# Mixture of experts on one core: units of four blocks, pages sorted by epoch, closing sums inside the expert stage

## The chip, the core and the metric

The kernel runs on one core of a Trainium2 chip. The metric is the device time of one execution, in microseconds.

## The reference, cut to what matters

`x` has 32 x 64 tokens of 256 numbers. Two layers of cross-attention, attention and feed-forward are added to it; the change lies in the last feed-forward, with 160 experts, of which each token takes eight.

```python
def _L1_ffn_ref(hidden_states, router_w, expert_bias, w_gate, w_down, w_gate_shared, w_down_shared):
    x = hidden_states.reshape(-1, 256)              # 2048 tokens
    probs = jax.nn.sigmoid(x @ router_w.T + expert_bias[None, :])
    top_w, top_idx = jax.lax.top_k(probs, 8)
    top_w = 2.5 * top_w / (jnp.sum(top_w, axis=-1, keepdims=True) + 1e-09)
    combine = jnp.zeros((2048, 160)).at[jnp.arange(2048)[:, None], top_idx].set(top_w)
    h1 = jax.nn.silu(jnp.einsum('th,eih->eti', x, w_gate))      # w_gate 160 x 128 x 256
    routed = jnp.einsum('eti,ehi->th', h1 * combine.T[:, :, None], w_down)   # 160 x 256 x 128
    shared = jax.nn.silu(x @ w_gate_shared.T) @ w_down_shared.T
    return routed + shared
```

## The kernel before

The program first computes two layers (cross-attention, attention, feed-forward each) on one core. The last feed-forward is the mixture of experts, and all that the change touches belongs to it. The 2048 tokens are 16 tiles of 128; a token and one of its eight experts make a pair, 16,384 pairs in all. A *page* holds 64 rows of one expert.

**Routing (`phase2`).** Tile by tile, VectorE finds the eight experts of each token and gives each pair a row: the rows of one expert fill pages, and a page that is not full is filled further by the next tiles. `count_pages` (L727) counts on VectorE, for each page number, what is needed to name its expert later. GpSimd scatters the token rows into `xs_d` in HBM, page by page (L722). The work of this phase is ordered by a planner that takes the `yield` numbers as due times. After the last tile `order_pages` (L739) sorts the at most 416 pages by expert on VectorE and TensorE (a page's key is its owner times 512 plus its number) and writes two tables: the owner of each place, and the page's number. The places are dealt to 32 *slots* with 13 *turns* each; slot s takes 13 successive places of the sorted list. Where a slot's next page has the same expert as its last one, 1000 is added to the owner, and the bounds check of the weight load then skips it: the slot keeps its weights.

**Expert stage (`experts`, L888).** A *double* is four pages, two blocks of 128 rows; 104 doubles m = 0 to 103 take the slots in turn, eight doubles per turn. So weights lie in 8 sets of 4 buffers of 256 KB (`DEEP = 8`). Each double goes through:
- `load` (L916): up to four weight loads on SP's queue, for two doubles at a time (`AT_ONCE = 2`), after `down(m - 8)` has freed the buffers;
- `rows_sp`, `rows_act` (L935, L943): four row fetches of 68 KB per double; of every two doubles' eight, three are on SP's queue and five on ScalarE's, six doubles ahead;
- `turn` (L956): four transposes of the fetched rows on TensorE and a copy of 512 columns on VectorE (L966);
- `up` (L968): 16 matmuls on half-height tiles and the silu of 256 columns on ScalarE (L982);
- `flip` (L984): two transposes and a copy of 256 columns on VectorE (L993);
- `down` (L995): eight matmuls, a copy of 512 columns on VectorE (L1008), and two scatters on GpSimd (L1012) that put 128 result rows each into `y_d` in HBM, at the row of the pair.

One step of the main loop issues the row fetches of m + 6, `down(m - 4)`, `flip(m - 3)`, `up(m - 1)`, `turn(m)` and two steps of `weigh` (L1015), which searches the routing weight of each pair on VectorE with two-input operations (L1022). Each engine works through its part of this list in order.

**Closing.** When all scatters have landed, 16 reads of 1 MB bring the eight result rows of each token of a tile into SBUF (L1090), through eight buffers. Ten tiles are summed on VectorE, eight scaled sums of 256 columns each (L1121); five and a half on TensorE by products with diagonal matrices (L1105) that ScalarE makes first (`spread`, L1035). Half of the last tile is summed on VectorE and joined at L1132. Sixteen stores end the program (L1144).

## Time and profile before

| | |
|---|---|
| median of 3 timed runs | 1583.08 us (1569.46 to 1589.88) |
| profiled execution | 1579.37 us, span 1577.9 us, mean granted TensorE clock 0.945 |
| first row of turned rows copied (start of the expert stage) | 1086.1 us |
| last scatter starts | 1522.7 us |
| closing reads issued | 1524.8 us |
| DMA | 179.43 MB, mean 114 GB/s |

The expert stage takes the last third of the span, and the closing about 53 us behind it. In the views below times are microseconds from the start of the span; PE is TensorE, DVE VectorE, ACT ScalarE, POOL GpSimd, SP SyncE; a q behind the name marks the engine's DMA issues. Matmuls are pipelined and their ends are modelled.

### The profile page before, as it was taken

Reading aid. Unit: us, or ns where it says so; the run is one execution under the profiler, and the core shown is the slowest. Engines: PE = TensorE matmul, PEld = TensorE weight load, DVE = VectorE, ACT = ScalarE, POOL = GpSimd, SP = SyncE. Lnnn points to the kernel's source line nnn. Section 1 sums busy time; section 2 is a strip of 40 time slices with the busy share of each in tenths; the row PEclk is TensorE's granted clock in tenths of the full one; section 3 lists DMA queues with packets and bytes.
Section 4 is the critical chain, followed back from the end, with each engine's and each line's share of the span. In section 5 each row is a group of like instructions: output and inputs, shape, how many; then the busy total and the mean of one; then the engine's idle time right before and its main releaser. Section 6 shows DMA issues by size and latency. Waiting matters only on the chain. (4 is left out here: it accounts for less than half of the span.)

```text
span 1577.9 us, 34488 instructions
## 1 busy us (share of the span) xinstructions
PE 1348.3 (85%) x11501; PEld 905.0 (57%) x11501; DVE 980.7 (62%) x2760; ACT 583.1 (37%) x1727; POOL 543.5 (34%) x721
## 2 busy tenths in 40 slices
PE   7999999999987998888888998675877878888756
PEld 4666676666754666566656666463545545555535
DVE  3765666656663578886788877754445554554547
ACT  3544545445443655655555554430000000000031
POOL 1101111011101145555555554551444444444430
PEclk9999999999995999999999999988899999999978
DMA  8523233232300011111111111137655655666548
GB/s 248 171 75 107 72 109 107 74 106 70 111 1 28 15 53 50 53 46 64 58 51 53 50 57 40 58 104 220 196 180 165 193 167 178 193 181 182 153 163 349
DMA packets 122575, 179.43 MB, mean 114 GB/s; under 512 B 23030, under 2 KB 90261, under 8 KB 120481
## 3 DMA queue, kind: packets, MB, share of 16 engines
q1 hardware_dynamic: 55152, 88.46, 18.0%
q10 hardware_dynamic: 51120, 54.10, 11.0%
q0 software_dynamic: 16128, 34.67, 6.2%
q8 instruction: 94, 1.54, 0.4%
q14 instruction: 81, 0.66, 0.1%
HBM read 184.59 MB, written 78.25 MB: 167 GB/s over the span
## 5 line engine op out<-in xcount | busy, mean ns | idle before, releaser
L1012 POOL DMA_INDIRECT y_d<-y,xg x208 | 203.3, 977 | 251.4 <-DVE y L1008 206.5
L982 ACT ACTIVATE ex<-bank 128x256 f32<-128x256 f32 x104 | 39.9, 383 | 402.9 <-PE bank L977 146.5
L966 DVE COPY ex<-bank 128x512 f32<-128x512 f32 x104 | 71.8, 691 | 185.1 <-remote 110.9
L722 POOL DMA_INDIRECT xs_d<-xw,slot_id x128 | 133.0, 1039 | 36.8 <-issue 31.2
L421 ACT ACTIVATE ex<-bank,nmC 128x256 f32<-128x256 f32 x256 | 119.4, 488 | 7.7 <-DVE nmC L415 7.1
L434 PE MATMUL bank<-ident,ex 128*128 128x128 f32 x512 | 81.0, 283 | 25.9 <-DVE pTC L440 12.7
L434 PEld LDWEIGHTS bank<-ident,ex 128*128 128x128 f32 x512 | 57.4, 142 | 72.5 <-issue 30.4
L1008 DVE COPY y<-bank 128x512 f32<-128x512 f32 x104 | 71.7, 690 | 35.5 <-PE bank L1002 15.8
L962 PE MATMUL bank<-ident,xg 128*128 128x128 f32 x416 | 77.7, 316 | 11.0 <-DMA xg<-xs_d 10.4
L415 DVE TENSOR_REDUCE nmC<-bank 128x2 f32<-128x512 f32 x128 | 81.9, 684 | 7.7 <-PE bank L406 7.7
L1406 ACT ACTIVATE sm<-sm,nm 128x256 f32<-128x256 f32 x128 | 63.5, 501 | 15.8 <-DVE nm L1398 15.8
L1298 PE MATMUL bank<-cT,wk0a 128*128 128x512 f32 x128 | 62.1, 609 | 8.0 <-DMA wk0b<-in_wk0b 8.0
L1608 POOL COPY recxB<-recB 128x128 f32<-128x128 f32 x32 | 8.4, 291 | 175.5 <-DVE recB L1603 175.5
L1269 POOL TENSOR_TENSOR stB<-stB,small 128x1 f32<-128x1 f32 x32 | 20.2, 633 | 141.0 <-DVE stB L1266 141.0
L962 PEld LDWEIGHTS bank<-ident,xg 128*128 128x128 f32 x416 | 49.1, 154 | 30.6 <-issue 19.8
L217 ACT COPY vvC<-bank 128x512 f32<-128x512 f32 x32 | 17.2, 589 | 121.5 <-PE bank L212 121.5
L1322 PE MATMUL bank<-wv0a,cT 128*128 128x512 f32 x128 | 60.3, 594 | 0.1
L474 PE MATMUL bank<-pTC,vvC 128*32 128x128 f32 x1024 | 44.8, 276 | 17.6 <-issue 17.5
L406 PE MATMUL bank<-kTC,qxC 32*128 32x256 f32 x512 | 49.6, 425 | 10.4 <-ACT ex L421 10.0
L421 ACT ACTIVATION_READ_ACCUMULATOR ex<-bank,nmC 128x1 f32 x256 | 56.4, 220 | 0.0
L440 ACT COPY pTC<-bank 128x512 f32<-128x512 f32 x80 | 47.8, 635 | 10.3 <-PE bank L434 10.3
L484 DVE TENSOR_TENSOR bothC<-bank,recT 128x512 f32<-128x512 f32 x16 | 11.1, 692 | 64.9 <-PE bank L474 64.9
(385 smaller groups left out, 3441.3 us busy)
## 6 DMA issues: line engine op xcount, KB each, us to landing
xs_d<-zeros ACTq DMA_DIRECT2D x16, 1768.0 KB, 7.1
pTC<-in_wexp SPq DMA_DIRECT2D x104, 256.0 KB
xg<-xs_d ACTq DMA_DIRECT2D x260, 68.0 KB
cT<-in_ctx SPq DMA_DIRECT2D x32, 512.0 KB, 3.8
wh<-in_wexp SPq DMA_DIRECT2D x52, 256.0 KB
cT<-in_wexp SPq DMA_DIRECT2D x52, 256.0 KB
kTC<-in_wexp SPq DMA_DIRECT2D x52, 256.0 KB
vvC<-in_wexp SPq DMA_DIRECT2D x52, 256.0 KB
```

The source lines that it names most:

```text
L406: last = pe.matmul(bank[hp][:, 256 * b:256 * b + 256], qx[z][rows, m, b, :, :].rearrange("p h t -> p (h t)"), kT[z][rows, m, 256 * b:256 * ...
L415: D.done(i, "dve", dve.tensor_reduce(nm[:, u, :], bank[hp][:, :].rearrange("p (b n) -> p b n", b=2), AX.X, ALU.max, negate=True), f"m{u}")
L421: last = act.activation(ex[:, u, 256 * b:256 * b + 256], bank[hp][:, 256 * b:256 * b + 256], ACT.Exp, bias=nm[:, u, b:b + 1], accum_out=su ...
L434: last = pe.transpose(bk[:, q * P:(q + 1) * P], ex[:, u, q * P:(q + 1) * P], ident[:, :])
L722: pool.indirect_dma_start(out=xs_d, out_offset=bass.IndirectOffsetOnAxis(ap=slot_id[z][:, k:k + 1], axis=0), in_=xw[z][:, k, :], in_offset ...
L962: last = pe.transpose(bk[:, (2 * c + g) * P:(2 * c + g + 1) * P], xg[:, m % FETCHED, g, c * P:(c + 1) * P], ident[:, :])
L966: T.done("dve", dve.tensor_copy(xgT[m % HELD], bk[:, :]))
L1008: D.done("dve", dve.tensor_copy(y[:, n, :, :].rearrange("p g n -> p (g n)"), bk[:, :]))
L1012: pool.indirect_dma_start(out=y_d, out_offset=bass.IndirectOffsetOnAxis(ap=who, axis=0), in_=y[:, n, g, :], in_offset=None, bounds_check=l ...
L1298: pe.matmul(bank[m][:, :], wka[:, m * P:(m + 1) * P], cT[z][:, 0, :], start=True, stop=False)
L1322: pe.matmul(bank[q][:, :], cT[z][:, 0, q * P:(q + 1) * P], wva[:, :], start=True, stop=False)
L1406: last = act.activation(sm[:, j, n, :], sm[:, j, n, :], ACT.Exp, bias=nm[:, h:h + 1], scale=-1.0, accum_out=sums[:, h:h + 1])
```

## The change

- **Units.** A unit is two doubles, that is eight pages or four blocks; there are 52, and four sets of eight weight buffers (the buffers' number is unchanged). `turn` and `down` still go double by double; `up` is followed by one silu of 512 columns and `flip` by one copy of 512 columns per unit. In one step of the main loop stand: the row fetches of m + 2, `turn(m)`, `down(m - 2)`, `flip(m - 1)`, `up(m)`, four steps of `weigh` and, late in the stage, early sums. SP's queue carries for each unit three row fetches, then the wait for `down` of the unit four earlier, then up to eight weight loads. SP reads eleven words of the table per unit and ScalarE five.
- **Epochs.** The tiles fall into three epochs: tiles 0 to 7, 8 to 11, 12 to 15. At the end of an epoch the counting adds 256 to the owner (`jump`), so that the sort is by epoch first and by expert within it. The epochs take 9, 2 and 2 turns. A page holds rows of one epoch, and at the start of an epoch's turns a slot's owner is compared with that of the place ahead of it in the list, so an expert's weights are loaded again in each epoch.
- **Closing sums inside the stage.** When the scatters of the first epoch have landed, SP reads tiles 0 to 7, one by one behind the loads of units 41, 42, 43, 45, 46, 48, 49 and 51, into three buffers that the weight search has left free. VectorE does 64 scaled sums straight into `X`, five per step from step 41 on. ScalarE makes 20 diagonals, two per step from step 38 on. Tiles 8 to 11 are read behind that, tiles 12 to 15 after the last scatter. At the end VectorE sums tiles 8, 9, 11, 12, 14 and half of 15, TensorE 10, 13 and half of 15. `WEIGHED` goes from 12 to 9 steps per tile. The first table moves to another buffer.

The diff, cut:

```diff
-DEEP = SLOTS // 4
-AT_ONCE = 2
+DEEP = SLOTS // 8
...
+UNITS = DOUBLES // 2
+SP_WORDS, ACT_WORDS = 11, 5
+EPOCH_KEYS = 256
+EPOCHS = ((8, 9), (4, 2), (4, 2))
...
+        link(dve.memset(jump[:, :], 1.0))
+        dve.memset(jump[:, EXPERTS - 1:EXPERTS], float(EPOCH_KEYS + 1 - EXPERTS)).then_inc(s_set, 1)
...
-            unsure = [c for c in range(CHUNKS) if P * (c + 1) > few and P * c < many]
+            ends_epoch = [sum(tiles for tiles, _ in EPOCHS[:n + 1]) - 1 for n in range(len(EPOCHS))]
+            mark = ones_e if j == TILES - 1 else jump if j in ends_epoch else owner
+            unsure = [c for c in range(CHUNKS) if P * (c + 1) > few and (P * c < many or j in ends_epoch)]
             for n, c in enumerate(unsure):
                 last = dve.scalar_tensor_tensor(out=(late[:, :], spot[:, 0, :])[n % 2], in0=ends[j % 2][:, 1:], scalar=page[:, c:c + 1],
-                                                in1=owner[:, :] if j < TILES - 1 else ones_e[:, :], op0=ALU.is_le, op1=ALU.mult, accum_out=counts[:, c, j:j + 1])
+                                                in1=mark[:, :], op0=ALU.is_le, op1=ALU.mult, accum_out=counts[:, c, j:j + 1])
...
+            dve.wait_ge(s_rows[0], 16 * TOPK * TILES // 2)
+            by_slot = lambda v, at, turns: v[:, at * SLOTS:(at + turns) * SLOTS].rearrange("o (u k t) -> o u k t", u=DEEP, k=8)
             dve.wait_ge(s_pages, 2)
             link(dve.tensor_copy(key, bank[7][0:1, 0:PAGES]))
-            link(dve.tensor_scalar(owners, key, PAGE_BITS, None, ALU.logical_shift_right))
-            link(dve.tensor_tensor(grid(same)[:, :, 1:], grid(owners)[:, :, 1:], grid(owners)[:, :, 0:TURNS - 1], ALU.is_equal))
-            dve.tensor_copy(by_turn(table[0])[:, :, 0:1], grid(owners)[:, :, 0:1])
-            link(dve.scalar_tensor_tensor(out=by_turn(table[0])[:, :, 1:], in0=grid(same)[:, :, 1:], scalar=1000.0, in1=grid(owners)[:, :, 1:],
-                                          op0=ALU.mult, op1=ALU.add))
-            for half in range(2):
-                dve.tensor_scalar(table[1][:, half * BLOCKS:(half + 1) * BLOCKS].rearrange("o (t d) -> o d t", t=TURNS),
-                                  key.rearrange("o (d h t) -> o d h t", h=2, t=TURNS)[:, :, half, :], (1 << PAGE_BITS) - 1, None, ALU.bitwise_and).then_inc(s_table, 1)
+            link(dve.tensor_scalar(owners, key, PAGE_BITS, EPOCH_KEYS - 1, ALU.logical_shift_right, ALU.bitwise_and))
+            link(dve.tensor_tensor(same[:, 1:], owners[:, 1:], owners[:, 0:PAGES - 1], ALU.is_equal))
+            link(dve.scalar_tensor_tensor(out=same[:, 1:], in0=same[:, 1:], scalar=1000.0, in1=owners[:, 1:], op0=ALU.mult, op1=ALU.add))
+            at = 0
+            for _, turns in EPOCHS:
+                units = slice(at * DEEP, (at + turns) * DEEP)
+                to_sp = table[0][:, SP_WORDS * units.start:SP_WORDS * units.stop].rearrange("o (t u k) -> o u k t", u=DEEP, k=SP_WORDS)
+                to_act = table[1][:, ACT_WORDS * units.start:ACT_WORDS * units.stop].rearrange("o (t u k) -> o u k t", u=DEEP, k=ACT_WORDS)
+                own, old, at_rows = (by_slot(v, at, turns) for v in (owners, same, key))
+                dve.tensor_copy(to_sp[:, :, 0:8, 0:1], own[:, :, :, 0:1])
+                dve.tensor_copy(to_sp[:, :, 0:8, 1:], old[:, :, :, 1:])
+                for dst, slots in ((to_sp[:, :, 8:11, :], slice(0, 6, 2)), (to_act[:, :, 0:4, :], slice(1, 8, 2)), (to_act[:, :, 4:5, :], slice(6, 7))):
+                    last = dve.tensor_scalar(dst, at_rows[:, :, slots, :], (1 << PAGE_BITS) - 1, None, ALU.bitwise_and)
+                at += turns
+            last.then_inc(s_table, 1)
...
+def load_weights(nc, a, which, m, w, s_w):
+
+    for k in range(8):
+        nc.sync.dma_start(w[m % DEEP * 8 + k], a["wexp"][bass.ds(which[k], 1)].rearrange("a p n -> (a p) n"),
+                          bounds_check="skip_entire_dma").then_inc(s_w[m % DEEP], 16)
...
     pe, dve, act, pool, sp = nc.tensor, nc.vector, nc.scalar, nc.gpsimd, nc.sync
-    UP, FLIP, DOWN, AHEAD, WEIGHED = 1, 3, 4, 6, 12
-    FETCHED, RESULTS, HELD = 16, 6, 4
+    FLIP, DOWN, AHEAD, WEIGHED = 1, 2, 2, 9
+    FETCHED, RESULTS, HELD = 16, 6, 2
...
+        whole, partial, half_k = (8, 9, 11, 12, 14), (10, 13, TILES - 1), TOPK // 2
+        diagonals = [(t, k) for t in partial for k in range(half_k if t == TILES - 1 else TOPK)]
+        room = flat(xw[1][:, :, :]), bh[:, :]
+        diag = [buf[:, n * P:(n + 1) * P] for buf in room for n in range(buf.shape[1] // P)]
+        by_rows = lambda v: v.rearrange("p (k n) -> p k n", k=TOPK)
+        early = [XN[:, 0:8, :], XN[:, 8:16, :], by_rows(flat(spots[:, :, :])[:, 0:TOPK * DIM])]
...
         def load(m):
-            for n in range(m, m + AT_ONCE):
-                D.wait(sp, "pe", n - DEEP)
-            load_weights(nc, a, table, range(m, m + AT_ONCE), w, s_w)
-
...
+            words = numbers_sp(nc, table, m, 0 if m else 8)
             room_for(sp, m)
-            for g in range(2):
-                fetch(sp, m, g, 0, upper[g])
-            room_for(sp, m + 1)
-            fetch(sp, m + 1, 0, 0, upper[2])
+            for g in range(3):
+                fetch(sp, m, g, 0, words[g - 3])
+            if m:
+                D.wait(sp, "pe", 2 * (m - DEEP) + 1)
+                load_weights(nc, a, words, m, w, s_w)
...
+            words = table[1][0:1, ACT_WORDS * m:ACT_WORDS * m + ACT_WORDS]
+            page = nc.values_load_multi_w_load_instructions(words, engines=[mybir.EngineType.Activation])[1]
+            room_for(act, m)
+            for g in range(4):
+                fetch(act, m, g, 1, page[g])
+            fetch(act, m, 3, 0, page[4])
 
         def turn(m):
-            bk = bank[m % 2]
-            pe.wait_ge(s_g[m % FETCHED], (m // FETCHED + 1) * 64)
-            T.wait(pe, "dve", m - 2)
...
+            pe.wait_ge(s_g[m % (FETCHED // 2)], (m // (FETCHED // 2) + 1) * 128)
+            for d in (2 * m, 2 * m + 1):
+                bk = bank[d % 2]
+                T.wait(pe, "dve", d - 2)
+                for c in range(2):
+                    for g in range(2):
+                        last = pe.transpose(bk[:, (2 * c + g) * P:(2 * c + g + 1) * P], xg[:, d % FETCHED, g, c * P:(c + 1) * P], ident[:, :])
+                T.done("pe", last)
+                T.wait(dve, "pe", d)
+                U.wait(dve, "pe", m - HELD)
+                T.done("dve", dve.tensor_copy(xgT[d % 4], bk[:, :]))
...
-            pe.wait_ge(s_w[m % DEEP], (m // DEEP + 1) * 64)
-            T.wait(pe, "dve", m)
+            pe.wait_ge(s_w[m % DEEP], (m // DEEP + 1) * 128)
+            T.wait(pe, "dve", 2 * m + 1)
             U.wait(pe, "act", m - 2)
-            for g in range(2):
...
+            U.done("act", act.activation(hidden[m % HELD], bk[:, :], ACT.Silu))
...
-            D.wait(dve, "pe", m - HELD)
-            V.done("dve", dve.tensor_copy(h[m % HELD], bk[:, 0:2 * P]))
+            D.wait(dve, "pe", 2 * (m - HELD) + 1)
+            V.done("dve", dve.tensor_copy(h[m % HELD], bk[:, :]))
...
         def spread(n):
             if n == 0:
                 act.wait_ge(s_wts, 1)
-                D.wait(act, "pe", DOUBLES - 1)
-            t, k = diags[n // TOPK], n % TOPK
+            t, k = diagonals[n]
             act.activation(diag[n], ident[:, :], ACT.Copy, scale=wts[:, t, k:k + 1]).then_inc(s_diag, 1)
+
+        def landed(queue, doubles):
+            for n in range(RESULTS):
+                queue.wait_ge(s_y[n], 32 * len(range(n, doubles, RESULTS)))
+
+        def arrived(engine, t):
+            if t < 10:
+                engine.wait_ge(s_early[t % 3], 16 * (t // 3 + 1))
+            elif t < 12:
+                engine.wait_ge(s_final[t - 10], 16)
+            else:
+                engine.wait_ge(s_w[t - 12], TURNS * 128 + 16)
+
+        def read(queue, t, ks=slice(0, TOPK), late=None):
+            into = late or (s_early[t % 3] if t < 10 else s_final[t - 10] if t < 12 else s_w[t - 12])
+            queue.dma_start(g[t][:, ks, :], mine[t][:, ks, :]).then_inc(into, 16)
+
+        def read_early(t):
+            if t == 0:
+                sp.wait_ge(s_wts, 1)
+                landed(sp, EARLY_DOUBLES)
+            if t >= 3:
+                sp.wait_ge(s_added, TOPK * (t - 2))
+            read(sp, t)
+
+        def add_early(n):
+            t, k = divmod(n, TOPK)
+            if n == 0:
+                dve.wait_ge(s_wts, 1)
+            else:
+                dve.wait_ge(s_added, n)
+            if k == 0:
+                arrived(dve, t)
+            dve.scalar_tensor_tensor(out=X[:, t, :], in0=g[t][:, k, :], scalar=wts[:, t, k:k + 1], in1=X[:, t, :],
+                                     op0=ALU.mult, op1=ALU.add).then_inc(s_added, 1)
+
+        mine = y_d.rearrange("(t p k) n -> t p k n", t=TILES, p=P)
+        outs = out.rearrange("(t p) n -> t p n", p=P)
+        turns_done = [sum(turns for _, turns in EPOCHS[:n + 1]) for n in range(len(EPOCHS))]
+        EARLY_TILES, EARLY_DOUBLES, MIDDLE_DOUBLES = EPOCHS[0][0], 2 * DEEP * turns_done[0], 2 * DEEP * turns_done[1]
+        when_read = dict(zip((41, 42, 43, 45, 46, 48, 49, 51), range(EARLY_TILES)))
+        ADD_FROM, ADD_EACH, SPREAD_FROM = 41, 5, 38
 
         for z in range(2):
             sp.wait_ge(s_rows[z], 16 * TOPK * TILES // 2)
             act.wait_ge(s_rows[z], 16 * TOPK * TILES // 2)
         for m in range(AHEAD):
             rows_act(m)
-        rows_sp(0)
...
+        for m in range(UNITS):
...
+            if m in when_read:
+                read_early(when_read[m])
+        for m in range(UNITS + DOWN):
+            if m + AHEAD < UNITS:
                 rows_act(m + AHEAD)
+            if m < UNITS:
+                turn(m)
             if DOWN <= m:
                 down(m - DOWN)
-            if FLIP <= m < DOUBLES + FLIP:
+            if FLIP <= m < UNITS + FLIP:
                 flip(m - FLIP)
-            if UP <= m < DOUBLES + UP:
-                up(m - UP)
-            if m < DOUBLES:
-                turn(m)
-                weigh(2 * m)
-                weigh(2 * m + 1)
...
+        landed(sp, MIDDLE_DOUBLES)
+        for t in (8, 9):
+            sp.wait_ge(s_added, TOPK * (t - 2))
+            read(sp, t)
+        D.wait(sp, "pe", DOUBLES - 2 * DEEP + 1)
+        for t in (10, 11):
+            read(sp, t)
+        for t in range(6):
+            sp.wait_ge(s_added, TOPK * (t + 1))
+            store(sp, t)
         for queue in (sp, act):
...
+            landed(queue, DOUBLES)
+        read(sp, 12)
+        read(act, 13)
+        read(sp, 14)
+        read(act, TILES - 1, slice(0, half_k))
+        read(act, TILES - 1, slice(half_k, TOPK), s_late)
...
-        pairs = [t for t in range(TILES) if sums[t] == "d"]
-        for i in range(0, len(pairs), 2):
+        for i in range(0, len(whole), 2):
```

## Rows read from the trace of the kernel before

**Rows 1.** The page: busy time of each engine, share of the span.
```profile
PE 1348.3 (85%) x11501; PEld 905.0 (57%) x11501; DVE 980.7 (62%) x2760; ACT 583.1 (37%) x1727; POOL 543.5 (34%) x721
```

**Rows 2.** Busy time of each engine by stretch, granted clock, DMA share, GB/s.
```profile
1084.00:1114.00 30.00, 21.10 (x166) 13.57 (x166) 12.05 (x37) 2.30 (x6) 5.90 (x6) 0.78 1.06 291
1120.00:1320.00 200.00, 162.46 (x1452) 101.79 (x1450) 103.29 (x281) 18.03 (x48) 96.06 (x98) 0.91 0.58 174
1320.00:1490.00 170.00, 137.80 (x1228) 88.61 (x1228) 89.01 (x240) 16.10 (x42) 79.44 (x82) 0.91 0.60 176
1498.00:1514.00 16.00, 15.18 (x142) 9.80 (x144) 8.49 (x15) 2.26 (x6) 8.54 (x9) 0.89 0.14 50
1540.00:1560.00 20.00, 13.20 (x50) 10.66 (x49) 15.96 (x40) 2.15 (x7) 0.00 (x0) 0.89 1.02 420
```

**Rows 3.** Copies of turned rows and scatters, the whole span.
```profile
L966 DVE COPY ex<-bank x104: 678/692/693, 1086.1 to 1511.0; 128x512 f32<-128x512 f32 x104
...
L1012 POOL DMA_INDIRECT y_d<-y,xg x208: 966/972/1093, 1099.5 to 1522.7; - x104
```

**Rows 4.** TensorE's timeline around 1396 us (start, duration, work).
```profile
1393.93 1.09 PE L977 MATMUL bank<-wh,ex 128*64 128x128 f32 x16
1394.96 0.66 PE L962 MATMUL bank<-ident,xg 128*128 128x128 f32 x4
1395.54 1.08 PE L1002 MATMUL bank<-pTC,ex 128*64 128x256 f32 x8
1396.56 0.44 PE L989 MATMUL bank<-ident,ex 128*128 128x128 f32 x2
1399.17 0.66 PE L977 MATMUL bank<-wout,ex 128*64 128x128 f32 x8 [2.17 <-issue]
```

**Rows 5.** The same stretch: GpSimd, then ScalarE.
```profile
1392.44 0.97 POOL L1012 DMA_INDIRECT y_d<-y,xg  x1 [2.16 <-DVE y L1008]
...
1396.37 0.97 POOL L1012 DMA_INDIRECT y_d<-y,xg  x1 [0.30 <-issue]
1400.68 0.97 POOL L1012 DMA_INDIRECT y_d<-y,xg  x1 [3.33 <-DVE y L1008]
...
1398.32 0.38 ACT L982 ACTIVATE ex<-bank 128x256 f32<-128x256 f32 x1 [5.87 <-remote]
```

**Rows 6.** Waits of TensorE, then VectorE, 1120 to 1498 us.
```profile
PE bank L977 <- issue: 64.9, 37, 2.6
...
DVE ex L966 <- remote: 104.5, 31, 4.1
```

**Rows 7.** SP's DMA queue from 1072 us on: packets, MB.
```profile
q1 hardware_dynamic: 32928, 57.28, 36.3%
```

**Rows 8.** VectorE's groups by shape, 1120 to 1498 us.
```profile
L1022 DVE SCALAR_TENSOR_TENSOR junk<-spots,tops,XN 128x160 f32<-128x160 f32 x116 | 39.7, 380 | 0.5
L993 DVE COPY ex<-bank 128x256 f32<-128x256 f32 x92 | 38.2, 415 | 0.7 <-issue 0.6
```

**Rows 9.** Timeline: an even tile's last scatter, page table, first loads, ninth copy.
```profile
1050.88 0.97 POOL L722 DMA_INDIRECT xs_d<-xw,slot_id  x1 [0.31 <-issue]
...
1071.29 0.17 DVE L781 COPY bh<-bothC 1x32 int32<-1x32 int32 x1
...
1073.68 4.00 SPq L884 DMA_DIRECT2D pTC<-in_wexp  x8
...
1120.22 0.69 DVE L966 COPY ex<-bank 128x512 f32<-128x512 f32 x1 [0.16 <-issue]
```

**Rows 10.** The closing: SP's first reads, VectorE's first and last sums.
```profile
1524.83 0.81 SPq L1090 DMA_DIRECT2D xg<-y_d  x2
...
1531.77 0.48 DVE L1121 SCALAR_TENSOR_TENSOR y<-xg,wts,X 128x256 f32<-128x256 f32 x1 [10.65 <-DMA xg<-y_d]
...
1533.16 4.83 DVE L1121 SCALAR_TENSOR_TENSOR y<-xg,wts,y 128x256 f32<-128x256 f32 x12
...
1575.74 0.42 DVE L1132 TENSOR_TENSOR X<-bank,y 128x256 f32<-128x256 f32 x1 [2.46 <-PE bank L1105]
```

More of the change, by code:

```diff
@@ L927, in numbers @@
-        def numbers(engine, half, block, n):
-            first = half * BLOCKS + block
-            return nc.values_load_multi_w_load_instructions(table[1][0:1, first:first + n], engines=[engine])[1]
-        def fetch(queue, m, g, half, page):
-            queue.dma_start(xg[half * PAGE:(half + 1) * PAGE, m % FETCHED, g, :], pages[bass.ds(page, 1)].rearrange("a p n -> (a p) n"),
-                            bounds_check="skip_entire_dma").then_inc(s_g[m % FETCHED], 16)
-        def rows_sp(m):
-            upper = numbers(mybir.EngineType.SP, 0, 2 * m, 3)
-            room_for(sp, m)
-            for g in range(2):
-                fetch(sp, m, g, 0, upper[g])
-            room_for(sp, m + 1)
-            fetch(sp, m + 1, 0, 0, upper[2])
@@ new lines, in experts, with room_for, fetch @@
+        g = [early[t % 3] for t in range(10)] + final
+        s_early, s_final, s_added = [sem(f"s_early_rows{z}") for z in range(3)], [sem(f"s_final_rows{z}") for z in range(2)], sem("s_added")
+        def room_for(queue, m):
+            for gone in range(2 * m - FETCHED, 2 * m + 2 - FETCHED):
+                if gone >= 0:
+                    queue.wait_ge(s_y[gone % RESULTS], (gone // RESULTS + 1) * 32)
+                    T.wait(queue, "pe", gone)
+        def fetch(queue, m, g, half, page):
+            queue.dma_start(xg[half * PAGE:(half + 1) * PAGE, (2 * m + g // 2) % FETCHED, g % 2, :], pages[bass.ds(page, 1)].rearrange("a p n -> (a p) n"),
+                            bounds_check="skip_entire_dma").then_inc(s_g[m % (FETCHED // 2)], 16)
@@ L1069, in experts @@
-        RING = len(g)
-        g = [v.rearrange("p (k n) -> p k n", k=TOPK) for v in g]
-        s_row, used = s_w, TURNS * 64
+            if m < UNITS:
+                up(m)
+                for b in range(4 * m, 4 * m + 4):
+                    weigh(b)
+            for n in range(ADD_EACH * (m - ADD_FROM), ADD_EACH * (m + 1 - ADD_FROM)):
+                if 0 <= n < TOPK * EARLY_TILES:
+                    add_early(n)
+            for n in range(2 * (m - SPREAD_FROM), 2 * (m + 1 - SPREAD_FROM)):
+                if 0 <= n < len(diagonals):
+                    spread(n)
@@ L1072, in experts @@
         s_sum = [sem(f"s_sum{z}") for z in range(2)]
         s_mix, s_copy, s_late, s_joined = sem("s_mix"), sem("s_copy"), sem("s_late_rows"), sem("s_joined")
-        mine = y_d.rearrange("(t p k) n -> t p k n", t=TILES, p=P)
-        outs = out.rearrange("(t p) n -> t p n", p=P)
-        place = {t: sums[:t].count(sums[t]) for t in range(TILES)}
-        for queue in (sp, act):
-            for n in range(RESULTS):
-                queue.wait_ge(s_y[n], 32 * ((DOUBLES - n - 1) // RESULTS + 1))
@@ L1094, in experts, with store @@
-        for n in range(len(diag)):
-            spread(n)
-        for t in diags:
-            n, bk = place[t], bank[place[t] % 4]
-            pe.wait_ge(s_diag, (n + 1) * TOPK)
-            if n >= 4:
-                pe.wait_ge(s_copy, n - 3)
+        s_out = sem("s_out")
+        def store(queue, t):
+            queue.dma_start(outs[t], X[:, t, :]).then_inc(s_out, 16)
+        landed(sp, MIDDLE_DOUBLES)
+        for t in (8, 9):
+            sp.wait_ge(s_added, TOPK * (t - 2))
+            read(sp, t)
@@ L1101, in experts @@
+        pe.wait_ge(s_diag, len(diagonals))
+        for n, t in enumerate(partial):
+            bk = bank[n]
             pe.matmul(bk[:, 0:DIM], ident[:, :], X[:, t, :], start=True, stop=False)
[L1102 to L1105 removed]
+            arrived(pe, t)
+            ks = [k for tile, k in diagonals if tile == t]
+            for k in ks:
+                last = pe.matmul(bk[:, 0:DIM], diag[diagonals.index((t, k))], g[t][:, k, :], start=False, stop=(k == ks[-1]))
@@ L1791, in program @@
                kT, vv, *prepared[0:3], sc)
-        experts(nc, a, sem, bank, ident, table, xs_d, y_d, X, tops, rates, spots, wts, spare, rings, dchain, out)
+        experts(nc, a, sem, bank, ident, table, xs_d, y_d, X, XN, tops, rates, spots, wts, bh, rings, dchain, out)
 def lay_out(i):
```

167 lines of the change are left out of this document (55 added, 112 removed).

## The prediction

> **What bounds the kernel now.** I read the share of busy time first, and only to see where not to look: no engine but TensorE is near its span [rows 1]. The change works in the expert stage, from the first turned rows at 1086 us to the last scatter at 1523 us [rows 3], in the page table ahead of it and in the closing sums behind it. Then the table of stretches. In the two long ones TensorE is busy 0.81 of the time at a granted clock of 0.91, VectorE 0.52, GpSimd 0.48, and the DMA engines 0.6 at 175 GB/s [rows 2]. Nothing is full, so a cycle of waits sets the pace. The pace itself comes from the 104 copies of turned rows: first 1086.1, last 1511.0, so 424.9 / 103 = 4.125 us per double, 8.25 us per two [rows 3].
>
> TensorE's own rhythm is shorter: up, turn, down and flip begin at 1393.93, 1394.96, 1395.54 and 1396.56, which is 3.0 us a double, and then `up` starts at 1399.17 after 2.17 us of idle [rows 4]. `up` waits for VectorE's copy of the turned rows, and in the table of waits that copy and this `up` carry nearly all of the stage's waiting: 104.5 us and 64.9 us [rows 6]. The cause shows beside it. GpSimd runs four scatters without a gap from 1392.44 to 1397.34 (4.90 us); ScalarE's silu, whose matmuls are shown as ended at 1395.02, starts only at 1398.32, 0.98 us after the fourth; the next scatter starts at 1400.68, 2.36 us later [rows 4, 5]. So what TensorE signals in the second half of such a row of scatters arrives late, after its end, and 4.90 + 0.98 + 2.36 = 8.24 us is the pace. That needs scatters and row or weight transfers together: from 1498 to 1514, when those transfers are over and the DMA share is 0.14, TensorE is busy 0.95 [rows 2].
>
> Last, the closing: reads of all 16 tiles are issued at 1524.83, the first sum starts at 1531.77, the last at 1575.74, and the span ends at 1577.9: 53.1 us in which TensorE has nothing but sums [rows 10].
>
> **The change, part by part.** All sums are made against the profiled execution, 1579.37 us with a span of 1577.9; 1.5 us lie outside it. It is 3.7 us under the median of the three timed runs, well inside their spread.
>
> *More weights.* From the reference's inputs I counted routing and pages by the kernel's own rule: 329 of 416 pages hold rows, and 129 weight loads are not skipped. The trace agrees: the SP queue moves 57.28 MB from 1072 us [rows 7], less 156 row fetches of 69,632 bytes and 12 MiB of closing reads leaves 33.8 MB, 129 loads of 262,144 bytes. Sorted by epoch the same count is 200, by turn 32, 21, 18, 17, 21, 19, 12, 16, 13, 21, 10, 0, 0, and the last eight units hold no rows at all. Units 4 to 35 then carry 137 loads (35.9 MB), 256 row fetches (17.8 MB) and 13.1 MB of scatter: 66.8 MB. With the DMA engines full at a share of 1.06 the same mix ran at 291 GB/s [rows 2], which gives 230 us, 7.2 us a unit. So transfers are a floor of 7.2 us in 32 units where now they have 40% to spare.
> By the Trainium skill (DMA: Bandwidth & Descriptors, Where 436 GB/s comes from) the HBM side binds such transfers at some 358 GB/s; worked out from that figure, an estimate, the floor would be 5.8 us and the loads would cost nothing. The row stands 19% below the page, and I go by the row.
>
> *Units of two doubles.* Matmuls, scatters (208) and issues of row fetches stay. Per unit one silu and one flip copy of 512 columns replace two of 256; on VectorE that is 0.69 for 2 x 0.415 us [rows 3, 8], a gain of 0.14 us under cover. What matters is the order: between `turn(m)` and `up(m)` TensorE now has two `down` and a flip of four, 2 x 1.02 + 0.66 = 2.7 us (four transposes take 0.66) [rows 4], where it has one `down` and a flip of two, 1.5 us, today. A signal 2 to 3 us late is mostly hidden from TensorE. But the row of four scatters stays, one per unit, and so do the 0.98 us behind it; then VectorE copies `y`, either at once (0.69 + 0.27 to the scatter's start) or behind two late turn copies (2 x 0.61 more). The cycle is 4.90 + 0.98 + 0.96 to 2.18 = 6.8 to 8.1 us. TensorE's own floor is 2 x 3.0 / 0.91 = 6.6 us. I take 7.7 us: the upper half of the cycle, since in 32 units transfers will run at 66.8 MB / 246 us = 271 of 291 GB/s and jitter will show.
>
> *Start.* The page table gets some 12 more one-partition VectorE operations at 0.17 us [rows 9], 2.1 us on the path to the first load. VectorE's new wait ahead of the table, for the even tiles' scatters, is free: the last of these starts at 1050.88, and the table's copy is at 1071.29 [rows 9]. Six more first loads are 1.57 MB, 5.4 us at 291 GB/s. The first eight doubles take 34.1 us today, against 33.0 for eight of the mean, in spite of 26 loads [rows 3, 9], so I take 3 us in all (bounds 2 to 7.5).
>
> *Units 36 to 38* hold 21 loads: 8.3 MB, 28.5 us against 23.1, less what two units of lead cover: 3 us (0 to 5.4).
>
> *Early sums.* 64 sums of 0.48 us [rows 10] move under units 41 to 53, 2.4 us per unit. VectorE has now 0.52 x 8.25 = 4.3 us of work per two doubles; from unit 36 the weight search is over (four operations of 0.38 per unit, 1.5 us less [rows 8]), so 5.2 of 7.7 us are full. Without that cover the 31 us come back. On SP's queue ten reads and their waits (scatters landed, a buffer summed) now stand ahead of later units' fetches and loads; these run two units ahead, about 15 us, and behind unit 41 there are 2 loads left. The 20 diagonals go to ScalarE, busy 0.09 [rows 2]. A read and sum that come late would hold VectorE, and with it `turn` and `up`.
> These sums will run beside GpSimd's scatters. The trace has the same meeting now: the search's two-input operations take 380 ns on average, and no scatter is longer than 1,093 ns against a median of 972 [rows 3, 8]. So a meeting costs at most 0.12 us, 64 x 0.12 = 8 us, inside the spare 2.5 us a unit.
> The Trainium skill (SBUF — State Buffer, Who interferes with whom) says that a VectorE instruction with two SBUF inputs and a GpSimd instruction that reads SBUF exclude each other, the later one blocked to the end; by it each sum could lose up to a scatter, which is the fourth rival below.
>
> *Closing.* Left are tiles 12 to 15. Reads land 6.9 us after their issue [rows 10]; then tiles 11 and 12 together (16 x 0.40 = 6.4 us, the spacing in the row of twelve), tile 14 (8 x 0.48), half of 15 (4 x 0.48), the join and the store (2.2 us): 6.9 + 6.4 + 3.9 + 1.9 + 0.4 + 2.2 = 22 us. Four MiB at 420 GB/s [rows 2] is 10 us, hidden. If tiles 8 to 11 are not read by then it is 8 us more: 19 to 30.
>
> *Sum.* First copy 1086.1 + 3; four units 34.1; 47 units at 7.7 = 361.9; burst 3; from the last unit's first copy to the closing reads 16 (now 13.8; two units' `down` follow instead of four doubles'); closing 22; outside 1.5. Total 1527.6, so 1528 us, 52 us less than the profiled run: 31 from the closing, 21 from the stage.
>
> **The rivals.**
> 1. *The late signals are covered wholly.* For it: 0.95 busy from 1498 on. Against it: that is a stretch with a DMA share of 0.14. 32 units at 7.2 and 15 at 6.6, no burst, closing 21: 1491 us; 6.6 throughout, 1472.
> 2. *The scatter cycle holds as it is,* 8.25 us per unit, since scatters, late signals and copies behind them are all still there. 47 x 8.25: 1553 us, the closing's gain alone.
> 3. *The weight slots take the place of the wait,* the case that ends slower. Loads of unit m wait for `down(m-4)`, two units and 0.7 us ahead of `up(m)`: 16.1 us at 7.7. Eight loads take 4.0 us to issue [rows 9], and 2.1 MB at half the full rate (rows and scatters take the other half) 14.4 us, and about 1 us to land: 19.4. It decides once most units need more than six loads, or the shared rate falls by a third; then a unit costs (19.4 - 0.7) / 2 = 9.4 us, 38 units: 1592 us. Against it: 4.3 loads on average.
> 4. *Sums and scatters exclude each other.* Scatters fill 4.9 of 7.7 us, so a sum waits 0.64 x 0.49 us, 20 us in all: 1548 us, at worst 62 us: 1590.
> 5. *The early sums don't fit,* reads landing too late for unit 41 onward: 31 us come back, 1559 us.
>
> **How the numbers follow.** Forecast 0.43 (its own range 1512 to 1545), rivals 0.22, 0.19, 0.07, 0.04 and 0.05. About 2% is what a measurement tells from no change: 1551 us and 1615 us. Faster: 0.43 + 0.22 + a third of rival 2 + half of 4 = 0.74; same 0.18; slower 0.08. The range reaches from the middle of rival 1 to above rivals 2 and 5: 1484 to 1562; outside are rival 3, the dear end of 4 and the cheap half of 1, under 0.2.
>
> **What would show it.** First copies of successive units 7.7 us apart, nearer 7.9 up to unit 38 and 7.4 after; GpSimd's four scatters still in a row once per unit; `up` idle under 1 us a unit; 200 loads; DMA share above 0.85 to unit 38; sums of tiles 0 to 7 inside the stage with no idle named after a read; 22 us from the last reads to the end. I am wrong if `up` waits for a load's semaphore in most units, if VectorE waits for a read of `y_d` in the stage, or if the pace after unit 40 is not below 8 us.

## The result, and the profile after

The changed kernel takes 1603.29 us (median of 10 runs, 1595.45 to 1609.55) against 1576.79 us for the kernel before on the same chips (10 runs). The ratio is 1.016 (95% interval 1.0128 to 1.0192): 1.6% slower, clear of the noise of these runs, though inside the 2% that the prediction takes for no change. 1528 us, 3% faster, was forecast. The profiled execution took 1607.12 us with a span of 1605.7.

First the page of the changed kernel: the span, the busy times, and the two lines of its chain of work that ended last.

```profile
span 1605.7 us, 33831 instructions
...
PE 1328.0 (83%) x11447; PEld 926.7 (58%) x11447; DVE 989.7 (62%) x2750; ACT 565.6 (35%) x1644; POOL 551.6 (34%) x721
...
SPq 17%; issue 8%; another core or an unknown queue 2%; ACTq 1%; DVE 1%; DMA 1%; POOL 1%; PE 1%; ACT 0%; DVEq 0%
SPq L901 7%; SPq L895 5%; SPq L946 5%; ACTq L946 1%; POOL y_d L1024 1%; DVE X L1168 1%; DMA y_d<-y,xg 1%; DMA xg<-y_d 0%; ACT ex L993 0%; PE bank L973 0%; PE bank L988 0%; DVE y L1020 0%; PE bank L1014 0%; DVE X L1085 0%
```

TensorE is less busy than before over the whole span [rows 1]. The chain has a new first entry, SP's issuing (17%): lines 901, 895 and 946 are the weight loads, the load of table words into SP's registers, and the row fetches. Busy time does not show this, since issuing is not counted in it.

The stretches of the expert stage, with the columns of [rows 2]:

```profile
1120.00:1320.00 200.00, 140.91 (x1260) 103.56 (x1260) 93.36 (x260) 12.54 (x21) 82.15 (x84) 0.86 0.76 230
1320.00:1440.00 120.00, 79.68 (x776) 59.25 (x776) 58.67 (x159) 7.77 (x13) 50.85 (x52) 0.93 0.72 221
1440.00:1560.00 120.00, 89.68 (x834) 66.96 (x834) 65.66 (x118) 14.14 (x34) 54.53 (x55) 0.87 0.65 190
```

TensorE is busy 0.70, 0.66 and 0.75 of these three, against 0.81 in [rows 2]; the transfers run at 190 to 230 GB/s and are not full. Copies of turned rows and scatters, as in [rows 3]:

```profile
L977 DVE COPY ex<-bank x104: 680/691/693, 1090.5 to 1560.9; 128x512 f32<-128x512 f32 x104
...
L1024 POOL DMA_INDIRECT y_d<-y,xg x208: 967/973/4840, 1108.9 to 1582.5; - x104
```

The pace is (1560.9 - 1090.5) / 103 = 4.567 us per double, 9.13 us per unit; it was 8.25 per two doubles [rows 3], and 7.7 was forecast. The waits of TensorE from 1120 to 1540 us answer to [rows 6]:

```profile
PE bank L973 <- DMA xg<-xs_d: 38.9, 17, 4.3
PE bank L988 <- issue: 34.5, 14, 5.2
PE bank L988 <- DMA wod<-in_wexp: 17.0, 6, 6.5
```

`turn` (L973) now waits for row fetches, `up` (L988) for weights (with those named for three more buffers 34.9 us in 18 waits). Both are issued by SP. The chain of waits of one stretch, 1240 to 1262 us, tells why they come late (first the shares by line, then pieces: start, duration, what):

```profile
by line: SPq L895 31.0%; issue 28.6%; SPq L901 26.8%; SPq L946 14.8%; SPq L889 0.4%; SPq L942 0.2%
...
1239.72 2.27 SPq L895
...
1246.00 0.70 SPq L901
...
1249.02 2.27 SPq L895
...
1259.08 2.27 SPq L895
```

Nearly the whole chain is SP's own work, and the longest pieces, 2.27 us each, are the register loads of L895. In 1120 to 1540 us no wait of SP is listed at all: it issues without a pause. The register loads of the changed kernel by source line, SP's and then ScalarE's (duration min/median/max in ns):

```profile
L895 SPq TENSOR_LOAD <-xw x53: 692/2272/3067, 1076.5 to 1549.0; - x53
...
L960 ACTq TENSOR_LOAD <-tern x52: 540/1123/1430, 1082.5 to 1545.1; - x52
```

and those of SP in the kernel before, with the longest entry of SP's waits from 1120 to 1498 us:

```profile
L881 SPq TENSOR_LOAD <-bh x52: 3/530/729, 1072.8 to 1494.5; - x52
...
L929 SPq TENSOR_LOAD <-tern x52: 3/670/1173, 1078.1 to 1491.2; - x52
...
SPq L875 <- PE bank L1002: 10.3, 8, 2.1
```

Two loads of 0.53 and 0.67 us have become one of 2.27. The changed table has rows of 11 words, 44 bytes. In every fourth unit such a row starts at a multiple of 16 bytes, and there the load takes some 1.16 us; in the three others it takes 2.27, that is 0.206 us for each word. ScalarE's rows of five words show the same, 0.54 and 1.12 us. By the Trainium skill (Runtime: NRT & Kernel Launch, Instruction fetch mechanics) such a load costs about 200 ns per register; the unaligned rows agree with it, the aligned ones do not: eight words take 0.53 us there.

The loads came as counted. SP's queue from 1076 us on, as [rows 7]:

```profile
q1 hardware_dynamic: 44448, 79.04, 48.3%
```

79.04 MB, less 156 row fetches, fourteen reads of 1 MiB and eight stores of 128 KiB, leaves 52.4 MB, 200 loads.

The closing, with GpSimd, VectorE and SP in turn, answers to [rows 10]:

```profile
1563.77 0.97 POOL L1024 DMA_INDIRECT y_d<-y,xg  x1 [1.82 <-DVE y L1020]
...
1577.37 4.84 POOL L1024 DMA_INDIRECT y_d<-y,xg  x1 [0.30 <-issue]
1582.52 0.97 POOL L1024 DMA_INDIRECT y_d<-y,xg  x1 [0.30 <-issue]
...
1580.89 0.48 DVE L1168 SCALAR_TENSOR_TENSOR X<-pTC,wts,X 128x256 f32<-128x256 f32 x1
1591.54 0.48 DVE L1168 SCALAR_TENSOR_TENSOR X<-xg,wts,X 128x256 f32<-128x256 f32 x1 [10.18 <-DMA xg<-y_d]
...
1584.65 0.80 SPq L1067 DMA_DIRECT2D xg<-y_d  x2
```

From the closing reads (1584.65) to the end of the span are 21.05 us; it was 53.1.

### The profile page after: what moved, and what is told of

Its sections match the earlier page's. It is cut to its first block and busy times, and to the rows that moved or that the text cites. A ratio compares the mean times of both kernels' runs of the same rounds, so it can differ in the third digit from the quotient of the medians.

```text
span 1605.7 us, 33831 instructions
## 1 busy us (share of the span) xinstructions
PE 1328.0 (83%) x11447; PEld 926.7 (58%) x11447; DVE 989.7 (62%) x2750; ACT 565.6 (35%) x1644; POOL 551.6 (34%) x721
## 5 line engine op out<-in xcount | busy, mean ns | idle before, releaser
L1024 POOL DMA_INDIRECT y_d<-y,xg x208 | 211.1, 1015 | 300.4 <-DVE y L1020 252.1
L977 DVE COPY ex<-bank 128x512 f32<-128x512 f32 x104 | 68.2, 688 | 219.0 <-PE bank L973 105.9
L993 ACT ACTIVATE ex<-bank 128x512 f32<-128x512 f32 x52 | 31.1, 597 | 453.6 <-remote 260.6
L973 PE MATMUL bank<-ident,xg 128*128 128x128 f32 x416 | 68.4, 317 | 57.4 <-DMA xg<-xs_d 49.9
L973 PEld LDWEIGHTS bank<-ident,xg 128*128 128x128 f32 x416 | 54.2, 162 | 70.0 <-DMA xg<-xs_d 55.2
L411 PE MATMUL bank<-kTC,qxC 32*128 32x256 f32 x512 | 50.7, 431 | 10.7 <-ACT ex L426 10.3
L988 PE MATMUL bank<-pTC,ex 128*64 128x128 f32 x416 | 33.0, 326 | 24.4 <-issue 20.6
```

What stands on the lines that cost most here:

```text
L973: last = pe.transpose(bk[:, (2 * c + g) * P:(2 * c + g + 1) * P], xg[:, d % FETCHED, g, c * P:(c + 1) * P], ident[:, :])
L977: T.done("dve", dve.tensor_copy(xgT[d % 4], bk[:, :]))
L1024: pool.indirect_dma_start(out=y_d, out_offset=bass.IndirectOffsetOnAxis(ap=who, axis=0), in_=y[:, n, g, :], in_offset=None, bounds_check=l ...
```

## The experiments

Each kernel was timed beside the kernel before on the same chip. Not all ran on one chip, so ratios and paces are compared below: the same kernel gave 0.9639 on one chip and 0.9703 on another (7 and 11), some 10 us. Kernels 5 to 8 shared a chip, and so did 9 to 11. The paces in this table are the first and last copy of turned rows, divided by 103 and doubled, from each kernel's profile.

| kernel | median us | ratio to before (95%) | pace, us per four blocks |
|---|---|---|---|
| before | 1576.79 | 1 | 8.25 |
| changed | 1603.29 | 1.016 (1.0128 to 1.0192) | 9.13 |
| 1 changed, aligned tables | 1569.29 | 0.9943 (0.9902 to 0.9983) | 8.50 |
| 2 changed, 53 weight loads | 1577.13 | 0.9976 (0.9935 to 1.0018) | 8.58 |
| 3 before, table off by one word | 1603.89 | 1.0168 (1.0143 to 1.0193) | 8.81 |
| 4 before, rows on ScalarE | 1583.83 | 1.0037 (1.0014 to 1.006) | 8.29 |
| 5 aligned, `down` first | 1560.63 | 0.9933 (0.9904 to 0.9961) | 8.39 |
| 6 aligned, rows on ScalarE | 1551.92 | 0.9872 (0.9837 to 0.9908) | 8.06 |
| 7 aligned, rows on ScalarE, `down` first | 1517.6 | 0.9639 (0.961 to 0.9668) | 7.52 |
| 8 aligned, half the scatters | 1492.9 | 0.9478 (0.9431 to 0.9525) | 7.06 |
| 9 as 7, late tiles summed after the scatters | 1523.0 | 0.9685 (0.9658 to 0.9713) | 7.60 |
| 10 as 7, 53 weight loads | 1515.45 | 0.9659 (0.9624 to 0.9695) | 7.45 |
| 11 as 7, again | 1525.12 | 0.9703 (0.9673 to 0.9733) | 7.49 |

My theory after the result (A) was that SP's queue sets the pace, its register loads above all. The rivals were the weight slots (B, the third rival of the prediction), the cycle of scatters and late signals (C, the second rival), and the extra transfers (D).

**1. Aligned tables.**

```diff
-SP_WORDS, ACT_WORDS = 11, 5
+SP_WORDS, ACT_WORDS = 12, 8
```

(The fourth row number of SP and three of ScalarE's words are padding.)

> The changed kernel with table rows of 12 words for SP and 8 for ScalarE instead of 11 and 5, so that each unit's row of the table starts at a multiple of 16 bytes; nothing else. Theory A (SP's queue, busy all the time with issuing, sets the pace): SP's table load falls from 2.04 us on average to about 0.8, the pace from 9.2 to 8.0 us per unit, some 55 us in 48 units: 1540 to 1560 us. Theory B (weights arrive late because their slots come free late, the third rival): SP only waits longer for the slots, 1603 us as before. Theory C (the row of four scatters and the late signals behind it hold the pace at 8.25 us as soon as nothing slower does): 1560 to 1570 us.

SP's register load, by source line:

```profile
L895 SPq TENSOR_LOAD <-xw x53: 3/749/1277, 1073.6 to 1513.3; - x53
```

34 us of the changed kernel's time (by the ratios) are these loads: B falls, since the slots are as they were. The rest of A's 55 us did not come; 1569 us lies at the dear end of C's range, and neither SP (no wait of it is listed) nor C can be excluded at 8.5 us.

**2. Few weight loads.**

```diff
-link(dve.scalar_tensor_tensor(out=same[:, 1:], in0=same[:, 1:], scalar=1000.0, in1=owners[:, 1:], op0=ALU.mult, op1=ALU.add))
+link(dve.tensor_scalar(same[:, 1:], owners[:, 1:], 1000, None, ALU.add))
```

> The changed kernel, in which every page after a slot's first in an epoch keeps the weights that lie there, so that 53 weight loads remain of 200; experts are computed with other experts' weights. Theory A (SP's queue): a skipped load still takes its turn in the queue and saves only 0.15 to 0.26 us of issue, 2.9 of them per unit 0.4 to 0.75 us: pace 8.5 us, 1565 to 1580 us. Theory B (slots and landing): no weights to wait for, the pace falls to the forecast's 7.7 us or less, 1535 us or less. Theory D (the extra transfers fill the DMA engines): the same, 1535 us or less.

1577 us: as A said, against B and D, which had 1535 or less. A skipped load still passes through the queue: SP's DMA instructions of L901 took 101 ns on average between 1120 and 1480 us, against 220 in the changed kernel.

**3. The kernel before with its table off by one word.**

```diff
-table = [buf.bitcast(I32)[0:1, 0:PAGES] for buf in (bh[:, :], ...)]
+table = [buf.bitcast(I32)[0:1, at:at + PAGES] for buf, at in ((bh[:, :], 1), (..., 0))]
```

> The kernel before, with the table of owners moved by one word (4 bytes) in its buffer, so that SP's load of eight words per two doubles is no longer at a multiple of 16 bytes and takes about 1.65 us instead of 0.49; nothing else. Theory A for the kernel before too (SP's queue sets its 8.25 us; it waits only 0.4 us of them): the pace goes up by 0.7 to 1.1 us, 36 to 57 us: 1610 to 1635 us. Theory C (row of scatters with late signals sets the 8.25 us, SP has room): 1577 us, no change.

```profile
L881 SPq TENSOR_LOAD <-bh x52: 1161/1686/2195, 1073.2 to 1533.3; - x52
```

The median load of eight words went from 0.53 to 1.69 us, 0.21 per word, and nothing else was touched: 25 us slower. So alignment alone moves this kernel by 1.7%. But of 1.16 us per two doubles only 0.56 came through, and 1603.89 us fits neither theory's range. The difference, 0.6 us, is my estimate of what the queue of the kernel before had to spare: SP and the cycle lay close together.

**4. The kernel before with all row fetches on ScalarE.**

```diff
-        rows_sp(0)
-        rows_sp(2)
...
-            if m + 2 < DOUBLES:
-                rows_sp(m + 2)
...
+            for g in range(2):
+                fetch(act, m, g, 1, held["lower"][m % 2 * 2 + g])
+                fetch(act, m, g, 0, held["upper"][m % 2 * 2 + g])
```

> The kernel before, with all eight row fetches of two doubles on ScalarE's queue, none on SP's (SP loses three fetches, their table load and waits, some 2.6 us of its 8.25; ScalarE gets them, from 4.3 to some 6.2 us). Theory A: the pace falls until the next limit, 6.6 to 7.7 us, 28 to 80 us less: 1500 to 1550 us. Theory C: the pace stays at 8.25 us, 1570 to 1585 us.

SP's waits from 1120 to 1480 us:

```profile
SPq L875 <- PE bank L990: 75.3, 17, 6.4
SPq L875 <- remote: 28.6, 12, 4.9
```

and of TensorE's waits in the same stretch the longest:

```profile
PE bank L965 <- issue: 63.1, 35, 2.5
```

SP now waits 104 us of 360, and the pace stays at 8.29. TensorE's wait at `up` is what it was (62.8 us in 36 waits before). In the kernel before SP was not what held the pace, and theory A falls for it; C holds.

**5, 6 and 7. Order and queue, each alone and both.** 5 moves `down(m - DOWN)` ahead of `turn(m)` in the main loop:

```diff
-            if m < UNITS:
-                turn(m)
             if DOWN <= m:
                 down(m - DOWN)
+            if m < UNITS:
+                turn(m)
```

6 gives each queue a table row of eight words and ScalarE all eight row fetches:

```diff
-            room_for(sp, m)
-            for g in range(3):
-                fetch(sp, m, g, 0, words[g - 4])
...
-            fetch(act, m, 3, 0, page[7])
+            for g in range(4):
+                fetch(act, m, g, 0, page[4 + g])
```

> The changed kernel with the 16-byte table rows, and in each step of the main loop down(m - 2) ahead of turn(m), so that VectorE copies y for the next scatters before the turned rows. Theory C (cycle of four scatters 4.93, late signals 1.1, then copies up to the next scatter): the copies take 0.96 us instead of 2.2, the cycle falls from 8.27 to 7.0, the time by up to 60 us: 1510 to 1530 us. Theory A (SP's queue, which in the aligned kernel still never waits, holds 8.4 us): 1565 to 1575 us, as the aligned kernel.

> The changed kernel with 16-byte table rows of eight words for each of the two queues, and all eight row fetches of a unit on ScalarE's queue; SP only loads weights (its work per unit falls by some 2.1 us). Theory A: the pace falls to 6.6 to 7.7 us, 1490 to 1535 us. Theory C: SP gets slack but the scatter cycle holds 8.27 us: 1560 to 1570 us.

> Both: all row fetches on ScalarE's queue and down(m - 2) ahead of turn(m), tables at 16 bytes. Theory C: cycle 7.0 us with SP out of the way, 1500 to 1525 us. Theory A alone: as the kernel with the rows on ScalarE, whatever the order.

By the paces 5 takes 0.11 us per unit off kernel 1 and 6 takes 0.44, but both together 0.98, more than the sum: there are two limits side by side. The times of 5 and 6 lie between the ranges of the two theories; 1517.6 us of kernel 7 is in C's. In 5 no wait of SP is listed from 1120 to 1420 us; it is held by SP's queue, and 6 by the cycle. Kernel 6, GpSimd, ScalarE and VectorE around one cycle, then SP's waits from 1120 to 1420 us:

```profile
1299.59 0.97 POOL L1022 DMA_INDIRECT y_d<-y,xg  x1 [3.35 <-DVE y L1018]
...
1303.42 0.98 POOL L1022 DMA_INDIRECT y_d<-y,xg  x1 [0.31 <-issue]
1307.96 0.97 POOL L1022 DMA_INDIRECT y_d<-y,xg  x1 [3.55 <-DVE y L1018]
...
1305.68 0.60 ACT L991 ACTIVATE ex<-bank 128x512 f32<-128x512 f32 x1 [7.72 <-remote]
...
1305.79 1.29 DVE L975 COPY ex<-bank 128x512 f32<-128x512 f32 x2 [4.25 <-issue]
...
SPq L901 <- PE bank L1012: 100.1, 31, 4.9
```

The fourth scatter ends at 1304.40; silu and the turned rows, whose inputs TensorE had finished before, start at 1305.68 and 1305.79, 1.3 us behind it; then VectorE copies turned rows twice and `y`, and the next scatter starts at 1307.96, 8.37 us after the one before it (1299.59). SP waits 123 us of 300. This is the cycle of the second rival with its copies behind two turned ones. The same in kernel 7, with `down`'s matmuls, then the waits of SP and the longest of TensorE (1120 to 1420 us), and the stretch:

```profile
1303.35 0.98 POOL L1022 DMA_INDIRECT y_d<-y,xg  x1 [2.58 <-DVE y L1018]
...
1307.20 0.98 POOL L1022 DMA_INDIRECT y_d<-y,xg  x1 [0.30 <-issue]
1311.02 0.97 POOL L1022 DMA_INDIRECT y_d<-y,xg  x1 [2.84 <-DVE y L1018]
...
1309.27 0.81 PE L1012 MATMUL bank<-vvC,ex 128*64 128x256 f32 x5 [1.01 <-issue]
...
1309.59 0.60 ACT L991 ACTIVATE ex<-bank 128x512 f32<-128x512 f32 x1 [6.91 <-remote]
...
1310.06 1.50 DVE L1018 COPY y<-bank 128x512 f32<-128x512 f32 x2 [3.03 <-issue]
...
SPq L901 <- PE bank L1012: 27.7, 38, 2.7
...
PE bank L1012 <- issue: 47.8, 77, 1.3
...
1120.00:1320.00 200.00, 153.29 (x1560) 116.84 (x1560) 116.17 (x327) 15.54 (x26) 101.13 (x104) 1.00 0.96 280
```

`y` is copied first, and the next scatter starts 0.96 us behind that copy's start; the cycle is 1311.02 - 1303.35 = 7.67 us. It is not the 7.0 us expected: the fourth scatter ends at 1308.18, `down`'s matmuls go on at 1309.27, and so the copy of `y` starts only at 1310.06, 1.88 us behind that end.

**8. Half the scatters.**

```diff
-                for g in range(2):
+                for g in range(1):
                     who = xg[:, d % FETCHED, g, DIM:DIM + 1].bitcast(U32)
...
+                act.dma_start(y_spaces[i], bc(zeros[:, 0:DIM].rearrange("p (q m) -> p q m", q=1), 1, TOPK)).then_inc(s_clear, 16)
```

> The aligned kernel with only the first of the two scatters of each double (half the result rows are left out, and y_d is filled with zeros in the first layer instead, which may cost up to 10 us there). Theory C: the cycle is 2.3 + 1.1 + 2.2 = 5.6 us, under TensorE's 6.6 us; pace 6.6 to 7.3 us, 1485 to 1525 us. Theory A with an SP queue that scatters do not slow: 8.2 us and 1565 us; with one that they do slow (its instructions take 0.7 us beside scatters): also near 7 us.

The pace falls by 1.44 us against kernel 1. SP, too, keeps up with 7.1 us per unit here, but with hardly a pause (4.5 us of waits from 1120 to 1420 us). So the scatters are a large part of the price, but this run does not tell C from an SP queue that scatters slow: a pace near 7 was expected of both.

**10. Kernel 7 with few loads** (the edit of 2).

> The kernel with rows on ScalarE and down first, and every page after a slot's first in an epoch keeps the weights that lie there: 53 weight loads instead of 200 (experts are computed with other experts' weights). Theory D (what holds that kernel at 7.6 us now is its transfers, 0.94 of the DMA engines' time): the pace falls to 6.7 to 7.2 us, the time to 1485 to 1503 us. Theory C (still the scatter cycle, 7.0 to 7.6 us): 1510 to 1518 us.

```profile
1120.00:1320.00 200.00, 155.78 (x1583) 118.26 (x1579) 119.11 (x332) 15.82 (x27) 102.81 (x106) 1.00 0.45 128
```

In this stretch the DMA share fell from 0.96 to 0.45, and the pace of the whole stage only from 7.49 or 7.52 to 7.45. (Of the 10 us to kernel 11 on the same chip 8 lie ahead of the first copy, 1085.5 against 1093.8 us.) The transfers do not hold kernel 7, although they come near to full: theory D falls here too, and C stands.

**9 and 11. The long scatter.**

```diff
+        landed(dve, DOUBLES)
         for i in range(0, len(whole), 2):
```

> The kernel with rows on ScalarE and down first, in which VectorE waits until all scatters have landed before it sums tiles 8 and 9. In that kernel the last but one scatter takes 4.05 us instead of 0.97 beside these sums. Theory: the sums hold that scatter up (VectorE's row of two-input sums and GpSimd's scatter exclude each other); then it takes 0.97 to 1.2 us, the closing reads are issued 2.5 to 3.5 us earlier, and the sums (17 x 0.40 us) fit into the 6.7 us until the reads land: 2 to 3.5 us less than the kernel without this wait. Rival: the scatter is long for another reason (the reads and stores on SP's queue beside it); then it stays at 4 us and the time is the same or up to 1 us more.

> The kernel with rows on ScalarE and down first once more, beside the two others on the same chip: 1510 to 1523 us.

GpSimd's scatters in kernel 9, then in 11 (ns min/median/max):

```profile
L1022 POOL DMA_INDIRECT y_d<-y,xg x208: 967/972/1217, 1106.9 to 1501.7; - x104
```

```profile
L1022 POOL DMA_INDIRECT y_d<-y,xg x208: 970/976/4052, 1105.0 to 1495.1; - x104
```

The long scatter is gone with the sums beside it, from 4.05 to 1.22 us at most, as the theory had it. The gain is not there (1523.0 against 1525.1 us, within the spread; the second was expected at 1510 to 1523). Kernel 9, its last scatter, its closing reads and a stretch between them:

```profile
1501.72 0.97 POOL L1022 DMA_INDIRECT y_d<-y,xg  x1 [0.30 <-issue]
...
1508.04 0.80 SPq L1065 DMA_DIRECT2D xg<-y_d  x2
...
1502.00:1505.00 3.00, 3.00 (x9) 2.37 (x8) 0.00 (x0) 0.00 (x0) 0.70 (x1) 0.50 0.92 297
```

The last scatter ended at 1502.69 and the reads were issued only at 1508.04, 5.3 us later, against 2.0 in kernel 11, and the sums then stood in front of the last tiles'. From the last unit's first copy to these reads are 22.1 us in kernel 9 and 22.3 in kernel 11: the long scatter did not set when the reads start. The DMA engines, which then carry the reads of the middle tiles and six stores, are 0.92 busy behind the last scatter; that its landing waited for these transfers is likely, and not tested.

## Why the prediction was wrong

By its own sum against the profiled execution:

| term | forecast | measured |
|---|---|---|
| first copy | 1089.1 | 1090.5 |
| four units | 34.1 | 34.4 |
| 47 units and the burst | 364.9 | 435.4 |
| last unit's first copy to the closing reads | 16 | 24.4 |
| closing | 22 | 21.1 |
| outside | 1.5 | 1.4 |

**The step that failed is "I take 7.7 us".** The 47 units and the burst took 435.4 us, 9.26 us a unit. The sum bounded the pace by scatters, signals, TensorE and transfers and left out SP's instructions. For the loads it priced transfers (7.2 us per unit); issuing them (4.0 us for eight) and landing stood only in the third rival. The table load, which the diff shows as 11 words at a stride of 11 words instead of eight at a stride of eight, got no price. The waits of SP in the kernel before were the warning: 10.3 us in 378 is a queue that is all but full. A queue with little to spare (kernel 3: some 0.6 us) was given a register load 1.1 us longer in three of four units, and per unit 1.4 more loads that are not skipped. Kernel 1 takes 34 us of the shortfall of 75 away; the rest went only with the rows moved and the copies in another order too (kernel 7).

**The second failure is smaller and lies in the same step.** I took 7.7 from a cycle of 6.8 to 8.1 us. With SP out of the way the written order gives 8.37 us in the cycle shown of kernel 6 and 8.06 over its whole stage: VectorE does copy `y` behind both turned rows, the dear end, where the sum took a value between the two. The late signals, 1.3 us in that cycle and 0.98 in [rows 5], differ less over many cycles (medians below). The argument that two `down` and a flip hide a late signal from TensorE did not hold: in kernel 6 the late silu reaches TensorE at the flip, which waits for it 33.1 us in 25 waits (1120 to 1420 us, up to 2.7 us). It was also beside the point, since the cycle runs over GpSimd and VectorE. The second rival, 8.25 us and 1553 us, is close to what the changed kernel does without SP's delay: kernel 6 measured 8.06 us and 1551.92. The other end of the cycle is real too, with the order turned round: kernel 7 runs at 7.5 and takes 1517.6 and 1525.1 us, near to what was forecast for the change itself.

**The third rival had the time and not the mechanism.** Its 9.4 us per unit and 1592 us are near to 9.13 and 1603, and `up` waiting for a load in most units was named as the sign of error. A load is named in 18 of some 46 units. But loads did not wait for slots: SP waits for nothing, and kernel 1, with the same slots, is 34 us faster. That the numbers are near is luck. Another sign named there did come: the pace after unit 40 is 8.6 us, not below 8 (first copies of units 40 and 51 at 1465.3 and 1560.3 us).

**Right were** the count of loads (200); what they cost in transfers, in so far as 147 of them less change little where SP has room (kernel 10); the start (to 1.4 us, with luck: the first copy comes at 1081.4 to 1095.1 us in the profiles of the changed kernel's variants); the fit of the early sums but for one wait (6.7 us for the first read in VectorE's waits from 1480 to 1585 us, a wait that the prediction excluded; the other sums ran beside the scatters); the closing, 31 us of gain forecast and 32 measured; and the reading that a cycle of scatters and late signals sets the pace of the kernel before (kernel 4), with SP's queue close beside it (kernel 3).

**The drain was 8 us longer than forecast.** From 1563.77 twelve scatters run without a gap, and one of them takes 4.84 us while VectorE sums tiles 8 and 9. By kernels 9 and 11 that one did not delay the closing reads, and what did is not shown. The fourth rival had spread such losses over the stage; there the median of all scatters is 0.97 us, and beside early sums they stay at 0.97 to 1.17:

```profile
1564.60 2.56 DVE L1085 SCALAR_TENSOR_TENSOR X<-XN,wts,X 128x256 f32<-128x256 f32 x5
...
1565.05 0.97 POOL L1024 DMA_INDIRECT y_d<-y,xg  x1 [0.30 <-issue]
```

An early sum waits for the one before it, so five of 0.48 us take 2.56; the sums of tiles 8 and 9 start 0.40 us apart, each before the last has ended. The Trainium skill (SBUF — State Buffer, Who interferes with whom) calls the port pair that the two share an exclusive lock; kernel 9 agrees in the place where the sums overlap, and no run shows a loss of that size where a sum starts only after the one before it.

## What to carry to other kernels

A DMA queue's engine has a time budget per cycle like any other, and the busy table does not show it: add up its register loads, skipped issues and real ones, look at how long it waits, and if it hardly waits, price every word that a change adds. Keep the words that a register load takes at multiples of 16 bytes. When an edit to one of two limits brings little, try both edits together before dropping either. The Trainium skill (Perfetto Trace Analysis, DMA Optimizations) says that, if descriptor generation is the bottleneck, balancing DMAs across the engines that can issue them may help; here SP's register loads and issues were one of two limits, and moving its row fetches to ScalarE gave 0.44 us per unit alone (kernel 1 to 6) and, with the order of the copies turned round, 0.87 us per unit or 43 us (kernel 5 to 7).
